# Four-head graph attention: table rows that carry a one per head, exponentials kept in PSUM

**Trace summary.** The page is one execution under the profiler, slowest core; times in us unless marked ns, Lnnn a source line. Parts: engine busy times, 40 slices in busy tenths (PEclk is TensorE's granted clock), DMA queues, the critical chain, the costliest instruction groups (busy, mean ns, idle before and its releaser), DMA issues. The chain is left out here.

```text
span 4145.3 us, 64847 instructions
## 1 busy us (share of the span) xinstructions
PE 2695.3 (65%) x14880; PEld 1903.9 (46%) x14882; DVE 2307.3 (56%) x6656; ACT 1478.8 (36%) x4433; POOL 1907.8 (46%) x1935
## 2 busy tenths in 40 slices
PE   6688859785355555536799944555555555555499
PEld 4552348223233343325799932333333334333387
DVE  8669967893487777736111134444445444444542
ACT  0359415780277777711344421111101111011144
POOL 0110010102577777750122266777774677777511
PEclk9789759897677676655899976777676686777689
DMA  0650038004577777720322123444443344444300
GB/s 10 157 127 0 3 74 210 0 17 144 152 198 198 190 195 197 178 70 26 99 76 77 57 83 86 100 100 101 100 100 65 92 100 100 101 99 100 70 28 18
DMA packets 259390, 404.17 MB, mean 98 GB/s; under 512 B 99720, under 2 KB 181174, under 8 KB 259198
## 3 DMA queue, kind: packets, MB, share of 16 engines
q0 software_dynamic: 101040, 302.00, 28.0%
q1 hardware_dynamic: 156416, 99.57, 9.8%
q10 hardware_dynamic: 1872, 1.85, 0.1%
HBM read 366.39 MB, written 36.88 MB: 97 GB/s over the span
## 5 line engine op out<-in xcount | busy, mean ns | idle before, releaser
L925 POOL DMA_INDIRECT gt_rows<-h_rows,gt_idx x960 | 1008.9, 1051 | 320.7 <-issue 289.7
L1105 PE MATMUL gt_part<-gt_wv,all_ident 128*128 128x260 f32 x1920 | 748.5, 558 | 615.0 <-DVE gt_wv L1008 615.0
L1105 PEld LDWEIGHTS gt_part<-gt_wv,all_ident 128*128 128x128 f32 x1920 | 508.2, 277 | 855.3 <-DVE gt_wv L1008 752.9
L1105 PE MATMUL att_part<-att_wv,all_ident 128*128 128x264 f32 x960 | 379.2, 563 | 338.9 <-ACT att_wv L1087 211.3
L925 POOL DMA_INDIRECT att_rows<-kv_rows,att_idx x480 | 509.5, 1061 | 148.6 <-issue 145.6
L1082 ACT ACTIVATE gt_wv<-gt_score 128x20 f32<-128x20 f32 x240 | 57.0, 238 | 1192.5 <-DVE gt_score L1002 1192.5
L1105 PEld LDWEIGHTS att_part<-att_wv,all_ident 128*128 128x128 f32 x960 | 255.4, 279 | 462.5 <-DVE att_wv L1008 306.1
L1087 ACT ACTIVATE att_wv<-att_rows,att_wv 128x32 f32<-128x32 f32 x1920 | 420.0, 308 | 3.9
L981 DVE TENSOR_TENSOR gt_prod<-gt_rows,gat_own 128x16 f32<-128x16 f32 x240 | 42.3, 176 | 586.1 <-SPq L903 563.1
L1008 DVE TENSOR_TENSOR gt_wv<-gt_rows,gt_wv 128x1024 f32<-128x1024 f32 x240 | 292.4, 1218 | 0.4 <-ACT gt_wv L1082 0.4
L1450 PE MATMUL ex_up<-ex_xe,ex_w 128*128 128x128 f32 x1760 | 208.6, 278 | 12.0 <-DVE ex_xe L1414 12.0
(11 more groups left out here) (466 smaller groups left out, 5228.6 us busy)
## 6 DMA issues: line engine op xcount, KB each, us to landing
ex_w<-in_W SPq DMA_DIRECT2D x16, 1024.0 KB
gt_rows<-h_rows,gt_idx POOLq DMA_INDIRECT x960
ixbs_parts_bc<-key_parts_s SPq DMA_DIRECT2D x14, 1024.0 KB
ixbs_parts_bc<-key_parts_s SPq DMA_DIRECT2D x28, 512.0 KB, 6.9
ixbd_parts_bc<-key_parts_d SPq DMA_DIRECT2D x14, 1024.0 KB
ixbd_parts_bc<-key_parts_d SPq DMA_DIRECT2D x28, 512.0 KB
att_rows<-kv_rows,att_idx POOLq DMA_INDIRECT x480, 3.8
y_rows<-ex_y POOLq DMA_DIRECT2D x55, 128.0 KB, 2.0
```

Of the source, the lines that this page charges most:

```text
L925: pool.indirect_dma_start(out=rows[:, k, r, :], out_offset=None, in_=table, in_offset=bass.IndirectOffsetOnAxis(ap=idx[:, k, r:r + 1], axi ...
L1105: last = pe.matmul(part[:, k, 0:h * av], c.ident[:, :], wv[:, k, r, :, :].rearrange("p h f -> p (h f)"), start=(r == 0), stop=(r == ROUNDS ...
```

**Starting point.**

- median of 3 runs: 4147.99 us (4137.59 to 4149.06)
- the profiled execution's own time: 4146.96 us
- its span, first to last instruction: 4145.3 us
- busy in the span: PE 65%, PEld 46%, DVE 56%, ACT 36%, POOL 46%
- granted TensorE clock, mean: 0.776
- the two GAT loops (first to last gather): 2522.0 to 3170.6 us and 3253.4 to 3903.7 us

**Computes.**

```
h = (h_in @ W).reshape(n, Hh, Cc)                 # Hh = 4 heads, Cc = 64
alpha_s = jnp.sum(h * a_s, axis=-1)
alpha_d = jnp.sum(h * a_d, axis=-1)
e = jax.nn.leaky_relu(alpha_s[src] + alpha_d[dst], 0.2)
m = jax.lax.stop_gradient(jax.ops.segment_max(e, dst, num_segments=n))
ex = jnp.exp(e - m[dst])
alpha = ex / jax.ops.segment_sum(ex, dst, num_segments=n)[dst]
out = jax.ops.segment_sum(h[src] * alpha[:, :, None], dst, num_segments=n)
return out.reshape(n, Hh * Cc) + b
```

**Modification.** Five edits, all for the two GAT layers (the 8-head attention keeps its code):

1. A table row gets 268 columns (`TW`): 4 groups of 64 columns of h and a one (`HW` = 260), then alpha_s and alpha_d. The ones in `own` are set once by two memsets at the start of `combine_and_project`, and GpSimd waits for them ahead of its first gather there.
2. ScalarE writes the exponentials of a chunk to `exps`, a new tile of four banks in PSUM, and nowhere else.
3. VectorE weights a chunk by one product of 1040 elements, rows times `exps`, whose 65th columns (1 times the exponential) are the weights. The rescaling takes its factor from `exps` too. In `wv` the fifth round, which held the rescaling factors, is gone.
4. The copy from PSUM to `own` becomes two, in both steps that make table rows: 256 columns in groups of 64, and 8 columns. In `combine_and_project` ScalarE makes them, in `project` VectorE.
5. The state of `acc` is one copy of 6500 elements, and the memset of ones is gone.

The core of the diff:

```diff
-        wv = m.sb("wv", [P, SLOTS, ROUNDS + 1, h, av])
+        wv = m.sb("wv", [P, SLOTS, ROUNDS + (1 if qk else 0), h, av])
+        exps = None if qk else m.ps("exps", [P, SLOTS, 512])
+        exps_of = lambda k: exps[:, k, 0:(ROUNDS + 1) * h].rearrange("p (r h) -> p r h", h=h)
...
-                    dve.tensor_copy(acc[:, :, :, 0:dh], own[:, :, 0:D].rearrange("p t (h d) -> p t h d", d=dh)).then_inc(state_set, 1)
-                    dve.memset(acc[:, :, :, dh], 1.0).then_inc(state_set, 1)
+                    dve.tensor_copy(acc[:, :, :, :].rearrange("p t h f -> p t (h f)"), own[:, :, 0:HW]).then_inc(state_set, 1)
...
                     dve.wait_ge(exped, n)
+                    if not qk:
+                        dve.tensor_tensor(w[:, 0:ROUNDS, :, :], row[:, :, 0:HW].rearrange("p r (h f) -> p r h f", f=av),
+                                          exps_of(k)[:, 0:ROUNDS, :].unsqueeze(3).to_broadcast([P, ROUNDS, h, av]), ALU.mult).then_inc(weighted, 1)
+                        return
...
-                    dve.tensor_tensor(a, a, wv[:, k, ROUNDS, :, dh:dh + 1].to_broadcast([P, h, av]), ALU.mult).then_inc(rescaled, 1)
+                    factor = wv[:, k, ROUNDS, :, dh:dh + 1] if qk else exps_of(k)[:, ROUNDS, :].unsqueeze(2)
+                    dve.tensor_tensor(a, a, factor.to_broadcast([P, h, av]), ALU.mult).then_inc(rescaled, 1)
...
-                        act.activation(wv[:, k, :, :, dh], score[:, k, :, :], ACT.Exp).then_inc(exped, 1)
+                        act.activation(wv[:, k, :, :, dh] if qk else exps_of(k), score[:, k, :, :], ACT.Exp).then_inc(exped, 1)
...
+                pool.wait_ge(ones_set, 2)
...
+                for own in owns:
+                    dve.memset(own[:, :, 0:HW].rearrange("p t (h f) -> p t h f", f=GC + 1)[:, :, :, GC], 1.0).then_inc(ones_set, 1)
+                dve.wait_ge(ones_set, 2)
...
-                    act.activation(h_out[:, t, :], prod[:, t % 2, 0:GW], ACT.Copy).then_inc(taken, 1)
+                    act.activation(h_out[:, t, 0:HW].rearrange("p (h f) -> p h f", f=GC + 1)[:, :, 0:GC],
+                                   prod[:, t % 2, 0:D].rearrange("p (h f) -> p h f", f=GC), ACT.Copy).then_inc(taken, 1)
+                    act.activation(h_out[:, t, HW:TW], prod[:, t % 2, D:GW], ACT.Copy).then_inc(taken, 1)
...
+HW = GH * (GC + 1)
+TW = HW + 2 * GH
...
-                    take_dve=lambda dve, t, prod: dve.tensor_copy(own[1][:, bass.ds(t, 1), :], prod[:, :, 0:GW]),
+            def take_dve(dve, t, prod):
+                row = own[1][:, bass.ds(t, 1), :].rearrange("p a f -> p (a f)")
+                dve.tensor_copy(row[:, 0:HW].rearrange("p (h f) -> p h f", f=GC + 1)[:, :, 0:GC], prod[:, 0, 0:D].rearrange("p (h f) -> p h f", f=GC))
+                return dve.tensor_copy(row[:, HW:TW], prod[:, 0, D:GW])
```

More of the change, by code:

```diff
@@ L980, in begin_scores @@
                     else:
-                        dve.tensor_tensor(prod[:, :, :], row[:, :, D:D + h], own[:, bass.ds(t, 1), D + h:D + 2 * h].to_broadcast([P, ROUNDS, h]),
+                        dve.tensor_tensor(prod[:, :, :], row[:, :, HW:HW + h], own[:, bass.ds(t, 1), HW + h:HW + 2 * h].to_broadcast([P, ROUNDS, h]),
                                           ALU.add).then_inc(multiplied, 1)
@@ L1490, in combine_and_project @@
         arrived = [m.sem(f"arrived{k}") for k in range(groups)]
-        (w_turned, w_copied, w_mult, extended, added, counted, averaged, rooted, inverted, normed, turned, copied, multiplied, taken, stored) = (
-            m.sem(s) for s in ("w_turned", "w_copied", "w_mult", "extended", "added", "counted", "averaged", "rooted", "inverted", "normed",
+        (ones_set, w_turned, w_copied, w_mult, extended, added, counted, averaged, rooted, inverted, normed, turned, copied, multiplied, taken, stored) = (
+            m.sem(s) for s in ("ones_set", "w_turned", "w_copied", "w_mult", "extended", "added", "counted", "averaged", "rooted", "inverted", "normed",
                                "turned", "copied", "multiplied", "taken", "stored"))
@@ L1496, in _ @@
             def _(pool):
+                pool.wait_ge(ones_set, 2)
                 def scatter(j):
                     for t in range(GROUP * j, GROUP * (j + 1)):
-                        pool.wait_ge(taken, t + 1)
+                        pool.wait_ge(taken, 2 * t + 2)
                         pool.indirect_dma_start(out=h_rows, out_offset=bass.IndirectOffsetOnAxis(ap=order[:, t:t + 1], axis=0),
@@ L1587, in multiply @@
                     if t >= 2:
-                        pe.wait_ge(taken, t - 1)
+                        pe.wait_ge(taken, 2 * t - 2)
                     for h in range(KC):
@@ L1976, in program @@
         q_rows, kv_rows, att_rows = dram("q_rows", (TABLE_ROWS, QW)), dram("kv_rows", (TABLE_ROWS, KVW)), dram("attended_rows", (TABLE_ROWS, D))
-        h_rows = [dram(f"h_rows{i}", (TABLE_ROWS, GW)) for i in range(2)]
+        h_rows = [dram(f"h_rows{i}", (TABLE_ROWS, TW)) for i in range(2)]
         y_rows = dram("y_rows", (MAX_SLOT_TILES + 1, P, D))
@@ L2007, in program @@
                 [(kv_rows[DUMMY:DUMMY + P, :], KVW, slice(D // QH, QW, D // QH + 1)), (q_rows[DUMMY:DUMMY + P, :], QW, None), (att_rows[DUMMY:DUMMY + P, :], D, None)]
-                + [(h_rows[i][DUMMY:DUMMY + P, :], GW, slice(D, D + GH)) for i in range(2)]
+                + [(h_rows[i][DUMMY:DUMMY + P, :], TW, slice(HW, HW + GH)) for i in range(2)]
                 + [(y_rows.rearrange("t p f -> (t p) f")[t * P:(t + 1) * P, :], D, None) for t in range(A_ROWS // P, MAX_SLOT_TILES + 1)])
@@ L2030, in program @@
         with Mem(nc, "gat") as p:
-            own = [p.sb(f"own{i}", [P, NT, GW]) for i in range(2)]
-            combine_and_project(nc, c, r, g.order, y_rows.rearrange("t p f -> (t p) f"), x, ga, vectors, own[0], h_rows[0])
-            attend(nc, c, g, "gt0", GH, own[0], None, h_rows[0], GW, None, False, bias_row=a.gb0)
-            project(nc, c, "gap1", ga[1], None, GW, 1, a=own[0][:, :, 0:D],
-                    take_dve=lambda dve, t, prod: dve.tensor_copy(own[1][:, bass.ds(t, 1), :], prod[:, :, 0:GW]),
+            own = [p.sb(f"own{i}", [P, NT, TW]) for i in range(2)]
+            combine_and_project(nc, c, r, g.order, y_rows.rearrange("t p f -> (t p) f"), x, ga, vectors, own, h_rows[0])
+            attend(nc, c, g, "gt0", GH, own[0], None, h_rows[0], TW, None, False, bias_row=a.gb0)
+            def take_dve(dve, t, prod):
+                row = own[1][:, bass.ds(t, 1), :].rearrange("p a f -> p (a f)")
+                dve.tensor_copy(row[:, 0:HW].rearrange("p (h f) -> p h f", f=GC + 1)[:, :, 0:GC], prod[:, 0, 0:D].rearrange("p (h f) -> p h f", f=GC))
+                return dve.tensor_copy(row[:, HW:TW], prod[:, 0, D:GW])
+            project(nc, c, "gap1", ga[1], None, GW, 1, a=own[0][:, :, 0:D], take_dve=take_dve,
                     scatter=lambda pool, t: pool.indirect_dma_start(
                         out=h_rows[1], out_offset=bass.IndirectOffsetOnAxis(ap=g.order[:, t:t + 1], axis=0), in_=own[1][:, t, :], in_offset=None))
-            attend(nc, c, g, "gt1", GH, own[1], None, h_rows[1], GW, None, False, bias_row=a.gb1)
+            attend(nc, c, g, "gt1", GH, own[1], None, h_rows[1], TW, None, False, bias_row=a.gb1)
             finish(nc, c, x, own[1], gw, gb, a, out, out_row)
```

10 lines of the change are left out of this document (5 added, 5 removed).

**Effect.** New time over old: 0.9754, so faster.

The changed kernel takes **4041.8 us** (median; 4032.2 to 4051.5), against 4143.8 us (4137.6 to 4150.2) for the kernel before, 8 runs of each on one chip. The ratio is 0.9754, 95% interval 0.974 to 0.9768. The difference of the medians is 102.0 us. The profiled executions are 113.2 us apart: 4146.96 us before, 4033.72 us after (span 4032.1 us).

What follows compares the result with a forecast made beforehand. GpSimd's gathers were taken to bound the GAT loops, some stretched by VectorE's weighting product. 4146.96 - 100.7 (weighting) - 0.2 (state) + 0.6 (first table) + 0.2 (second table) = 4047 us, range 4034 to 4064.

Steps and rivals of the forecast that it cites:

- The weighting from PSUM, -100.7 us: GAT loops: with its second input in PSUM, VectorE's product L1008 holds no gather; 100.7 us less over both layers.
- the rival of no gain, 4147 us: GAT loops: the gathers are held by something that stays, such as rows or L1008's length; 4147 us, chance 0.04.
- rows 6: Profile rows: a gather begun 0.04 us ahead of L1022, one input in PSUM, took 0.95 us; held, 1.28.
- Without this edit it would now meet them: GAT loops: a rescaling (L1016) left on SBUF would now meet gathers; its PSUM factor gains and loses nothing.
- What holds gathers next: GAT loops: L981, L991 and L1002, short with two SBUF inputs, might hold gathers; 0 taken, at most +9 us.
- The case at 3308.95: GAT loop, earlier trace: a gather reaching its point as L1002 begins takes 0.95 us, cited as not stretched.
- The rival of a fixed step with a short instruction: GAT loops: L981 or L1002 catches one gather per chunk; 43 us come back, 4090 us, chance 0.04.
- the slower case: GAT loops: repeated PSUM reads stretch the 1040-element product to 4.5 us and VectorE becomes the bound; 4382 us, chance 0.03.
- Rows of 1072 bytes: GAT loops: longer table rows raise the DMA engines' share to 0.47, far from full; 0 us.
- The state, -0.2: Ahead of each GAT loop's first gather: the copy grows +0.10, the memset goes -0.18; -0.2 us for two layers.
- Building the second table, +0.2: Second table: VectorE's extra 8-column copy comes ahead of the first scatters, later ones hide; +0.2 us (0 to 0.4).
- Building the first table, +0.6: First table: GpSimd waits for two memsets, +0.1 us, and last scatters for ScalarE's extra 8-column copies, +0.5 us.

Runs made afterwards that it cites:

- experiment 4: The changed kernel with VectorE's weighting product made once more per chunk, the extra result overwritten: 4046.2 us, ratio 0.9768.
- experiment 5: The changed kernel with VectorE's weighting product made twice more per chunk, the extra results overwritten: 4185.0 us, ratio 1.01.
- experiment 1: The changed kernel with the exponentials' tile back in SBUF instead of PSUM, all else as changed: 4150.4 us, ratio 1.0015.
- experiment 2: The kernel before, but ScalarE writes the exponentials twice and only the weighting takes its factor from PSUM: 4041.8 us, ratio 0.9759.
- experiment 3: The kernel before, but ScalarE writes the exponentials twice and only the rescaling takes its factor from PSUM: 4150.5 us, ratio 1.0009.
- experiment 7: The changed kernel with the 8-head attention's weighting and rescaling also reading exponentials from PSUM; its score product stays: 4027.3 us, ratio 0.9721.
- experiment 8: The changed kernel with row buffers declared free early and the 8-head attention's exponentials and query in PSUM: 3972.7 us, ratio 0.9588.
- experiment 6: The changed kernel with the row buffers declared free before the state is copied: 4036.5 us, ratio 0.9742.
- experiment 9: The changed kernel with the 8-head attention's exponentials and query in PSUM, without early release of the buffers: 3987.3 us, ratio 0.9603.

**Why the prediction was right, point by point.**

**What bounds the loops: right.** Experiments 4 and 5 show both sides: 295 us of VectorE's work cost nothing that can be measured as long as a chunk's stays under 5.00 us, and the loop lengthens once it passes. The rest of the gathers' time stands: 4 x (946 + 304) ns.

**The weighting from PSUM, -100.7 us: right,** shown by undoing it together with the rescaling's (1), by doing it alone (2), by doing the rescaling's alone (3) and by the traces (101.0 us less in the two loops). The Trainium skill (SBUF — State Buffer, § Who interferes with whom) says that a VectorE product with both inputs in SBUF contends with GpSimd's reads. The traces agree for 260 elements and more: 228 gathers held by L1010 from SBUF, none of 233 from PSUM. The same section infers that such a product leaves the issue of a DMA alone. Here the measurements decide against it: that inference is the rival of no gain, 4147 us, and 4041.8 were measured.

**That one input in PSUM frees the gather "by rows 6": right, but rows 6 do not carry it.** That gather reaches its point 0.09 us into L1022, and so early an instruction with both inputs in SBUF holds nothing either. In the 8-head loop of the kernel before, 35 gathers reach their point in the first 0.17 us of the score product (L979), and none is over 0.96 us; the product itself is up to 0.07 us longer instead. The 86 that reach it later are all held to 0.81 to 0.82 us after its end. One of each:

```profile
1222.26 1.33 DVE L979 TENSOR_TENSOR att_prod<-att_rows,at_own 128x1056 f32<-128x1056 f32 x1 [1.52 <-SPq L903]
1222.30 0.95 POOL L925 DMA_INDIRECT att_rows<-kv_rows,att_idx  x1 [0.30 <-issue]
...
1227.62 1.26 DVE L979 TENSOR_TENSOR att_prod<-att_rows,at_own 128x1056 f32<-128x1056 f32 x1 [0.80 <-SPq L903]
...
1228.07 1.63 POOL L925 DMA_INDIRECT att_rows<-kv_rows,att_idx  x1 [0.30 <-issue]
```

What carries the reading is later meetings of the same trace: 31 gathers of the GAT loops reach their point 0.28 to 0.36 us into L1022 and none is over 0.96 us. Held, the one below would have taken 1.10:

```profile
2953.77 0.43 DVE L1022 TENSOR_TENSOR gt_acc<-gt_acc,gt_part 128x260 f32 x1 [0.45 <-PE gt_part L1105]
2953.91 0.95 POOL L925 DMA_INDIRECT gt_rows<-h_rows,gt_idx  x1 [0.30 <-issue]
```

**"Without this edit it would now meet them" (rescaling): right in kind, and small.** It is 12 held gathers and 1.8 us in experiment 2. For the experiment I had reckoned with 5 us.

**What holds gathers next, 0 taken of at most 9 us: right.** The instructions of 16 to 20 elements with both inputs in SBUF held none. The case at 3308.95 in the earlier trace rows says little by itself, as its point falls at the very start of L1002; but these instructions last only 0.17 us or little more, so a point inside one is nearly always early in it, where the long ones hold nothing either. The rival of a fixed step with a short instruction, 43 us, did not occur. In the 8-head loop the score product, the weighting and the rescaling held 110 gathers, as was expected of that loop.

**VectorE's own time and the repeated read from PSUM: right.** 1231 ns with 1240 as the upper value named; the slower case needed 4.5 us. **The exponential into PSUM: right** that it is hidden; it became shorter, 191 ns for 238. **Rows of 1072 bytes: right,** the DMA share is 0.47 as worked out. **The state, -0.2: right,** twice 0.08 us. **Building the second table, +0.2: right in size,** nothing shows: from the end of VectorE's last long operation ahead of it to the last scatter 39.8 us pass before and 39.7 after.

**Building the first table, +0.6: too much.** The 25 scatters and their waits took 33.9 us before (25.2 busy, 8.7 idle) and 34.0 us after (25.6 and 8.4). The second copy of 8 columns, 172 ns, is there, but ScalarE's pair is not what GpSimd's last scatters wait for longest: their waits for ScalarE sum to 2.0 us after and 2.6 before. From the step's first gather to the layer's first gather 113.4 us pass in both kernels. The term was off by half a microsecond.

**The time.** 4047 against a median of 4041.8. The sum started from an execution of 4146.96 us, 3.1 us above the median of the eight runs; that and the tables' 0.8 leave 1.3 us of the difference of 5.2 without a name.

**What to carry to other kernels.**

Where GpSimd issues gathers, compare the mean of a gather with its median before looking at waits: a stretch is busy time, and no list of waits shows it. Then look for VectorE's long instructions with both inputs in SBUF and move one input to PSUM, the small repeated one that ScalarE writes anyway; where PSUM is full, cut the instruction into pieces. Do all of them in a loop: with two of three done the 8-head loop's gathers still took 504.0 us, with all three 454.2 (experiments 7 and 8). The stretch that is left varies from trace to trace by up to 19 us in the same code, so compare small edits only when it is gone (experiments 6 and 9).

**What the runs showed of the hardware that I had not expected.**

- A factor read 65 times over from PSUM costs nothing more than from SBUF: 1231 and 1235 ns for 1040 elements, and 1254 and 1265 ns for the 1056 of the score product, whose query is one row of 264 read four times (the 1265 includes products that waited up to 0.07 us for a gather).
- A VectorE instruction with two inputs in SBUF holds no gather whose point falls in its first 0.14 us; the instruction itself can then become longer (L979, 1.33 for 1.26 us). In ten kernels of this case, over all such instructions of 260 elements and more, 596 gathers were let through, the latest with its point 0.17 us in, and 2093 were held, the earliest at 0.15.
- A long copy with its one input in SBUF holds none: with the early release 8 gathers reach their point inside the 6.92 us copies of the state, and none is over 0.98 us (experiments 6 and 8).
- Back-to-back instructions of 260 elements with two inputs in SBUF leave GpSimd an opening at the start of each: 27.4 us of stretch with four pieces, 103.7 us (1011.9 - 960 x 0.946) with one instruction.
- The exponential of 20 columns takes ScalarE 191 ns into PSUM and 219 ns into 20 adjacent columns in SBUF (experiment 1). Into a strided column in SBUF it takes 238 ns, or 222 ns where one into PSUM goes just ahead of it (experiment 2).
- Gathers whose point falls at a two-input instruction of 16 to 20 elements, 0.17 us long, stay at 0.94 to 0.98 us. One of 260 elements, 0.42 us long, holds them to 1.20. Lengths between were not tried.
